# Storing 124 rows of the band product instead of 128 in the first window

## The chip, the cores and the metric

The kernel runs on one core of one Trainium2 chip. The metric is device time in microseconds, as the median of several executions; before the change it is 3301.04 us (three runs, 3295.79 to 3303.62).

## The reference, cut to what matters

The program computes three "triangle" layers and one mamba layer, each added to its input, on x of shape 1 x 256 x 256 x 32. The change touches the triangle layers. One of them computes:

```python
xn = _ln(x, norm_scale, norm_bias)
left = (xn @ Wl + bl) * mask * sigmoid(xn @ Wlg + blg)
right = (xn @ Wr + br) * mask * sigmoid(xn @ Wrg + brg)
out_gate = sigmoid(xn @ Wog + bog)
out = _banded_ingoing(left, right, 4)      # out[i, k, h] = sum over |d| <= 4 of left[i + d, i, h] * right[i + d, k, h]
out = _ln(out, out_norm_scale, out_norm_bias) * out_gate
return out @ Wo + bo
```

Row i of the band product needs rows i - 4 to i + 4 of `right`. The hidden size is 64, and there are 256 rows and 256 columns, all float32.

## The kernel before, in words

A layer runs as a list of steps (STEPS), the same in all three layers, that each engine walks in the same order; semaphores connect the engines. Three phases of a layer overlap. In the first, 32 units of x are normalised and projected to `right`, which SyncE stores from the tile ring (6 slots) to the HBM tensor right_factor (store_right, line 788), two stores of 256 KiB for each unit. In the second, the band product is made in 34 chunks q of four hidden channels each. GpSimd fetches a window of 128 rows of right_factor into rwin (`late` in the trace, three slots; load_window, line 1304, 512 KiB) and builds the banded left factor in lwin. TensorE multiplies (line 948) two tiles a chunk, t = 2q and 2q + 1. VectorE moves each from PSUM to vwin, three slots (line 1237). SyncE stores the slot to the HBM tensor band_out (v_dram; store_window, line 819). In the third phase SyncE loads band_out back (load_out, line 808), and the units are normalised, gated, projected and added to x.

Chunks 0 to 15 are the first window: rows 0 to 127 of `right`, in whose product the rows 124 to 127 lack neighbours. Chunks 16 to 31 are the second window, rows 120 to 247, of which rows 124 to 243 are stored. Chunks 32 and 33 are the corner, the last rows, and are stored to corner_out (line 823) through a pattern of 8 x 16 runs of 4 KiB.

The waits around the stores are these. VectorE, before it writes a vwin slot, waits until the store three chunks back has landed (line 1236). GpSimd fetches the window for chunk q when TensorE is done with chunk q - 3. SyncE works its queue in order: before the first load of band_out (load_out with n == 0) it waits for all stores of chunks 0 to 15, and behind that stand the last right_factor stores, for all of which GpSimd waits before it fetches chunk 16 (right_stored). A DMA's semaphore counts 16 when it has landed.

Of the kernel before, what the change touches and what calls it, by code (L numbers as in the profile page):

```python
# [5 lines left out]
P = 128  # L6
# [488 lines left out]
BAND = 4  # L495
# [13 lines left out]
def triangle_layers(nc, w, scratch, x3, shared):  # L509
# [4 lines left out]
    with ExitStack() as ctx:  # L514
# [107 lines left out]
        def band_bank(t):  # L622
            st = STEPS[tile_step[t]]
            j = st["band"].index(t)
            return (1, 7, 0)[j] if tile_step[t] < A3_STEP[0] else (7, 2, 3)[j]
# [151 lines left out]
        with nc.Block() as block:  # L777
            @block.sync
            def _(sp):
# [30 lines left out]
                def store_window(l, q):  # L810
                    slot = at[l, "chunk", q]
                    t = 2 * q + 1
                    for tt in (t - 1, t):
                        sp.wait_ge(free[band_bank(tt)], use[l, "band", tt])
                    if q < 32:
                        w_, hc = divmod(q, 16)
                        lo, hi = (0, P) if w_ == 0 else (BAND, P - BAND)
                        row = w_ * WIN_B
                        sp.dma_start(v_dram[row + lo:row + hi, HC * hc:HC * hc + HC, :].rearrange("j h k -> j (h k)"),
                                     vwin[lo:hi, slot, :]).then_inc(win_stored[slot], 16)  # L820
                    else:
                        c0 = HC * (q - 32)
                        sp.dma_start(bass.AP(corner_dram.tensor, corner_dram.offset + c0 * COLS,
                                             [[8 * COLS, 8], [HID * COLS, 16], [1, HC * COLS]]), vwin[:, slot, :]).then_inc(win_stored[slot], 16)
# [13 lines left out]
                for l in range(LAYERS):  # L838
                    if l > 0:
                        sp.wait_ge(full[3], use[l - 1, "y2", 2 * UNITS - 1])  # L840
                        sp.wait_ge(free[3], use[l - 1, "y2", 2 * UNITS - 1])
                    for dst, name in layer_loads:
                        sp.dma_start(dst[tuple(slice(None) for _ in dst.shape)], w[f"l{l}_{name}"]).then_inc(w_loaded, 16)
                    for s, st in enumerate(STEPS):
                        for n in STEPS[s + 1]["a3"] if s + 1 < len(STEPS) else ():
                            load_out(l, n)
                        for n in st["val1"]:
                            store_right(l, n)
                        for t in st["band"]:
                            if t % 2 == 1:  # L850
                                store_window(l, t // 2)
                        if l == LAYERS - 1:
                            if s == 60:
                                t = TILES - 1
                                sp.wait_ge(full[band_bank(t)], use[l, "band", t])
                                for dst, name in shared.weights:
                                    sp.dma_start(dst[tuple(slice(None) for _ in dst.shape)], w[name]).then_inc(shared.w_in, 16)
                            for n in st["bc3"]:
                                store_x(n)
                                if n == 15:  # L860
                                    sp.wait_ge(x_stored[0], 16 * 4 * UNITS)
                                    hand_over(0, 64)
                                    hand_over(64, P)
                                if n == 27:
                                    sp.wait_ge(x_stored[1], 16 * 4 * 12)
                                    hand_over(P, first_row(28, 0))
                                    hand_over(first_row(16, 1), 8 * 28)
# [650 lines left out]
```

## Time and profile before

| | |
|---|---|
| median of 3 runs | 3301.04 us |
| the profiled execution's own time | 3303.62 us |
| its span, first to last instruction | 3301.8 us |
| granted TensorE clock, mean | 0.936 |
| TensorE busy | 2664.9 us (81%) |
| VectorE busy | 2516.6 us (76%) |
| GpSimd busy | 1989.3 us (60%) |
| ScalarE busy | 1904.1 us (58%) |
| DMA queue of SyncE (q1) | 450.82 MB, 52.4% of 16 engines |
| DMA queue of GpSimd (q0) | 59.00 MB, 6.5% |
| band_out stores of 512 KB / of 480 KB | 48 / 48 |

Busy time is the time in which an engine executed instructions. The DMA share is the mean over 16 DMA engines of the time their packets took, so 1.00 means all sixteen are busy and 0.50 can mean eight of them or all for half of the time. A window is a stretch of the span given in microseconds from its start. The three triangle layers take about the first 1400 us, the mamba layer the rest.

### The profile page before, as it was taken

The numbers are of one execution on the slowest core, as the hardware profiler recorded it, in microseconds if no ns is written. First come the engines' busy times: TensorE is split into PE (matmuls) and PEld (weight loads), VectorE is DVE, ScalarE is ACT, GpSimd is POOL, SyncE is SP. The second block draws the span as 40 slices with busy tenths as digits, with TensorE's granted clock in tenths as the row PEclk, the third lists the DMA queues.
The fourth block names the chain that finished last, engine by engine and source line by source line (L and its number), as shares of the span: only waits on it lengthen the run. The fifth ranks groups of instructions, "written<-read, shape, count | busy, mean of one in ns | idle before, by whom it ended". The sixth has DMA issues, their size and how long they took to land.

```text
span 3301.8 us, 39492 instructions
## 1 busy us (share of the span) xinstructions
PE 2664.9 (81%) x12378; PEld 799.5 (24%) x12378; DVE 2516.6 (76%) x2227; ACT 1904.1 (58%) x2344; POOL 1989.3 (60%) x1216
## 2 busy tenths in 40 slices
PE   4888878888788875468888888887888888888886
PEld 1233122331223311122222222222222222222221
DVE  4555545555555443349999999999999999999998
ACT  2524545245462333276767777776777777676772
POOL 1444233442335420248787888878788887878886
PEclk9989989899899987779999999999999999999998
DMA  3588315883138855556767676776757676676865
GB/s 139 191 285 245 101 39 160 291 253 116 52 124 292 259 148 128 120 116 157 168 144 175 141 176 148 162 165 149 172 140 180 144 168 160 152 169 142 183 140 118
DMA packets 276832, 537.44 MB, mean 163 GB/s; under 512 B 60024, under 2 KB 171072, under 8 KB 275824
## 3 DMA queue, kind: packets, MB, share of 16 engines
q1 hardware_dynamic: 242208, 450.82, 52.4%
q0 software_dynamic: 17568, 59.00, 6.5%
q10 hardware_dynamic: 16944, 26.17, 3.2%
q8 instruction: 66, 1.08, 0.1%
q14 instruction: 46, 0.38, 0.0%
HBM read 396.55 MB, written 139.33 MB: 162 GB/s over the span
## 4 chain that ended last, share of the span: by engine, by line
issue 17%; PE 17%; DVE 16%; ACT 3%; DMA 2%; POOL 1%; DVEq 0%; ACTq 0%; POOLq 0%; SPq 0%
DVE m_pb L420 10%; PE m_pb L270 5%; PE m_py L253 5%; DVE m_hs L425 4%; PE m_misc L218 3%; PE m_misc L237 2%; ACT m_da L377 1%; DMA m_dtb<-dt_rows 1%; PE m_misc L224 1%; PE m_py L249 1%; DVE m_gated L407 1%; DMA dt_rows<-m_dt 1%; ACT m_xg L300 1%; POOL m_hs L451 0%; DVEq L424 0%
## 5 line engine op out<-in xcount | busy, mean ns | idle before, releaser
L451 POOL TENSOR_TENSOR m_hs<-m_hs,m_cs 128x1024 f32<-128x1024 f32 x512 | 1205.5, 2359 | 343.1 <-DVE m_hs L425 343.1
L425 DVE TENSOR_TENSOR_SCAN m_hs<-m_da,m_pb 128x1024 f32<-128x1024 f32 x512 | 1170.7, 2287 | 31.6 <-ACT m_da L377 6.5
L270 PE MATMUL m_pb<-m_dtx,late 64*128 64x512 f32 x2048 | 597.8, 649 | 217.7 <-DVE m_hs L425 217.2
L377 ACT ACTIVATE m_da<-m_dtb,m_a_neg 128x1020 f32<-128x1020 f32 x512 | 579.7, 1143 | 286.2 <-DMA m_dtb<-dt_rows 189.5
L420 DVE TENSOR_TENSOR m_pb<-m_pb,m_bs 128x1024 f32<-128x1024 f32 x512 | 620.5, 1212 | 33.6 <-PE m_pb L270 33.3
L253 PE MATMUL m_py<-m_hs,late 128*64 128x512 f32 x2048 | 566.3, 632 | 62.3 <-POOL m_hs L451 62.3
L1372 POOL TENSOR_TENSOR t_xc<-t_xc,big 128x512 f32<-128x512 f32 x96 | 119.2, 1266 | 409.4 <-DVE big L1278 409.4
L1148 ACT ACTIVATE t_sq<-t_bank 128x512 f32<-128x512 f32 x192 | 105.5, 595 | 371.1 <-PE t_bank L1013 370.7
L270 PEld LDWEIGHTS m_pb<-m_dtx,late 64*128 64x128 f32 x2048 | 168.0, 188 | 614.2 <-DVE m_hs L425 546.4
L1252 DVE SCALAR_TENSOR_TENSOR t_xc<-t_bank,t_vec,t_xc 128x512 f32<-128x512 f32 x96 | 72.1, 751 | 283.1 <-PE t_bank L967 283.1
L948 PE MATMUL t_bank<-late,t_lwin 128*128 128x256 f32 x816 | 226.1, 414 | 52.8 <-ACT big L1163 34.7
L1369 POOL TENSOR_TENSOR t_sq<-big 128x512 f32<-128x512 f32 x96 | 103.7, 1080 | 251.0 <-ACT big L1132 187.1
L1160 ACT ACTIVATE t_gate<-t_bank,t_small 128x512 f32<-128x512 f32 x192 | 121.6, 683 | 196.0 <-PE t_bank L957 191.9
L253 PEld LDWEIGHTS m_py<-m_hs,late 128*64 128x64 f32 x2048 | 103.0, 137 | 475.4 <-issue 301.0
L1270 DVE SCALAR_TENSOR_TENSOR t_tile<-t_bank,t_small,t_gate 128x512 f32<-128x512 f32 x192 | 135.2, 746 | 108.4 <-issue 76.4
L1237 DVE TENSOR_TENSOR t_vwin<-t_bank,t_mask_k 128x512 f32<-128x512 f32 x204 | 139.3, 689 | 99.7 <-PE t_bank L948 78.4
L1304 POOL DMA_DIRECT2D late<-right_factor x96 | 56.9, 593 | 236.4 <-PE t_bank L948 169.0
L948 PEld LDWEIGHTS t_bank<-late,t_lwin 128*128 128x128 f32 x816 | 150.3, 199 | 178.2 <-issue 108.4
L369 ACT COPY m_cs<-m_misc 128x512 f32<-128x512 f32 x128 | 68.7, 589 | 197.0 <-PE m_misc L237 197.0
L1013 PE MATMUL t_bank<-t_tile,t_center 64*64 64x512 f32 x768 | 132.5, 715 | 60.7 <-DMA t_tile<-band_out 60.7
L300 ACT ACTIVATE m_xg<-big,m_gn_bias,m_gn_scale 64x512 f32 (+1 forms) x128 | 163.7, 1279 | 2.0 <-issue 0.3
L1262 DVE TENSOR_TENSOR t_tile<-t_bank,t_gate 128x512 f32<-128x512 f32 x192 | 123.2, 683 | 50.3 <-ACT t_gate L1153 46.0
(152 smaller groups left out, 3670.8 us busy)
## 6 DMA issues: line engine op xcount, KB each, us to landing
m_dtb<-dt_rows SPq DMA_DIRECT2D x512, 512.0 KB, 6.1
late<-right_factor POOLq DMA_DIRECT2D x102, 512.0 KB, 5.4
right_factor<-t_tile SPq DMA_DIRECT2D x192, 256.0 KB, 2.9
t_tile<-band_out SPq DMA_DIRECT2D x183, 256.0 KB, 4.1
band_out<-t_vwin SPq DMA_DIRECT2D x48, 512.0 KB
band_out<-t_vwin SPq DMA_DIRECT2D x48, 480.0 KB
dt_rows<-m_dt ACTq DMA_DIRECT2D x64, 256.0 KB, 3.3
t_xc<-in_x_cm SPq DMA_DIRECT2D x4, 2048.0 KB, 14.6
```

What stands on the lines that cost most here:

```text
L253: m = nc.tensor.matmul(py[q][D * n:D * n + D, :], gather[:, dg, :], hs[:, s % H_RING, half(n)], start=False, stop=(dg == DG - 1), skip_gro ...
L270: m = nc.tensor.matmul(pb[s % 2][:, half(n)], spread[rows, dg, :], dtx[par][rows, half(q)], start=True, stop=True)
L300: m = nc.scalar.activation(xg[par][P // 4 * shift:P // 4 * shift + P // 2, q, :, first:first + T], xm[rows, :, bass.ds(SUB * k, SUB)].rear ...
L377: nc.scalar.activation(da[:, s % DA_RING, :, 1:T], dtb[s % DTB_RING][:, :].rearrange("p (r t) -> p r t", t=T)[:, :, 1:T], ACT.Exp, scale=a ...
L420: nc.vector.tensor_tensor(pb[s % 2][:, :], pb[s % 2][:, :], bs[q][:, :], ALU.mult).then_inc(u_done, 1)
L425: nc.vector.tensor_tensor_scan(hs[:, s % H_RING, :], da[:, s % DA_RING, :, :].rearrange("p r t -> p (r t)"), pb[s % 2][:, :], 0.0, ALU.mul ...
L451: nc.gpsimd.tensor_tensor(hs[:, s % H_RING, :], hs[:, s % H_RING, :], cs[q][:, :], ALU.mult).then_inc(hc_ready, 1)
L948: m = nc.tensor.matmul(bank[b][:, e * COLS:(e + 1) * COLS], lwin[:, slot, LROW * h + BAND:LROW * h + BAND + P], rwin[:, slot, h * COLS:(h ...
L1013: m = nc.tensor.matmul(bank[p][o:o + HID, :], center64[HID * hs:HID * hs + HID, HID * hs:HID * hs + HID], tile[HID * hs:HID * hs + HID, sl ...
L1237: nc.vector.tensor_tensor(vwin[:, slot, UNIT * j:UNIT * j + UNIT].rearrange("p (h k) -> p h k", k=COLS), bank[b][:, :].rearrange("p (h k) ...
L1262: nc.vector.tensor_tensor(tile[:, slot, :], bank[p][:, :], gate[:, at[l, "open", n, p], :], ALU.mult).then_inc(free[p], 1)
L1270: nc.vector.scalar_tensor_tensor(tile[:, at[key], :], bank[2 + p][:, :], bias[:, 1:2], gate[:, at[l, "sig", n, p], :], ALU.add, ALU.mult). ...
```

## The change

The bounds of the rows that one chunk of the first window stores: from rows 0 to 127 to rows 0 to 123. The rows 124 to 127 of band_out were written by both windows; now the second alone writes them.

```diff
@@ -814,7 +814,7 @@
                         sp.wait_ge(free[band_bank(tt)], use[l, "band", tt])
                     if q < 32:
                         w_, hc = divmod(q, 16)
-                        lo, hi = (0, P) if w_ == 0 else (BAND, P - BAND)
+                        lo, hi = (0, P - BAND) if w_ == 0 else (BAND, P - BAND)
                         row = w_ * WIN_B
                         sp.dma_start(v_dram[row + lo:row + hi, HC * hc:HC * hc + HC, :].rearrange("j h k -> j (h k)"),
                                      vwin[lo:hi, slot, :]).then_inc(win_stored[slot], 16)
```

P is 128 and BAND is 4. The order of instructions is the same on every engine; only the shape of 48 stores differs. SyncE's queue before, at the end of the first window's chunks in the first layer (right_factor and band_out are HBM tensors, t_tile and t_vwin SBUF; the last number is a count of equal rows):

```order
L819 DMA band_out<-t_vwin 128x1024
L788 DMA right_factor<-t_tile 128x2x256 x2
L819 DMA band_out<-t_vwin 128x1024 x2
L788 DMA right_factor<-t_tile 128x2x256 x4
L808 DMA t_tile<-band_out 128x2x256 x2
```

The same place of SyncE's queue in the changed kernel:

```order
L819 DMA band_out<-t_vwin 124x1024
L788 DMA right_factor<-t_tile 128x2x256 x2
L819 DMA band_out<-t_vwin 124x1024 x2
L788 DMA right_factor<-t_tile 128x2x256 x4
L808 DMA t_tile<-band_out 128x2x256 x2
```

Nothing moved: the stores stand where they stood, between the right_factor stores and ahead of the first loads, with 124 rows in place of 128.

## Rows read from the trace of the kernel before

**Rows 1.** Page, busy tenths in 40 slices of the span (82.5 us each)
```profile
PE   4888878888788875468888888887888888888886
DMA  3588315883138855556767676776757676676865
```

**Rows 2.** Timeline of SyncE's queue, first layer: start, duration, instruction
```profile
148.70 0.33 SPq L819 DMA_DIRECT2D band_out<-t_vwin  x1
...
155.73 0.33 SPq L819 DMA_DIRECT2D band_out<-t_vwin  x1
...
218.14 1.12 SPq L819 DMA_DIRECT2D band_out<-t_vwin  x2
219.99 4.26 SPq L788 DMA_DIRECT2D right_factor<-t_tile  x4
225.00 0.94 SPq L808 DMA_DIRECT2D t_tile<-band_out  x2
226.33 1.02 SPq L788 DMA_DIRECT2D right_factor<-t_tile  x2
```

**Rows 3.** Timeline of GpSimd, same place; idle time before and releaser in brackets
```profile
230.98 0.58 POOL L1304 DMA_DIRECT2D late<-right_factor  x1 [15.97 <-DMA right_factor<-t_tile]
```

**Rows 4.** Windows, the three stretches from first band_out store to first load
```profile
core 0: us, PE busy (x) PEld busy (x) DVE busy (x) ACT busy (x) POOL busy (x), PEclk, DMA share, GB/s
148.70:225.00 76.30, 64.65 (x376) 30.93 (x378) 45.47 (x68) 21.70 (x32) 34.98 (x36) 0.90 0.85 290
576.21:651.66 75.45, 64.33 (x370) 31.39 (x376) 45.45 (x68) 21.70 (x32) 35.02 (x36) 0.88 0.84 292
1000.88:1074.18 73.30, 62.06 (x370) 30.46 (x376) 45.29 (x68) 21.69 (x32) 35.03 (x36) 0.92 0.86 301
```

**Rows 5.** Waits in 148:225: us in total, times, longest
```profile
DVE t_vwin L1237 <- DMA band_out<-t_vwin: 7.2, 3, 3.7
```

**Rows 6.** DMA view of 148.7:225, traffic and issues by line
```profile
DMA packets 11464, 22.12 MB, mean 290 GB/s; under 512 B 1006, under 2 KB 7746, under 8 KB 11458
...
band_out<-t_vwin SPq DMA_DIRECT2D x16, 512.0 KB
late<-right_factor POOLq DMA_DIRECT2D x13, 512.0 KB, 7.0
right_factor<-t_tile SPq DMA_DIRECT2D x26, 256.0 KB, 4.9
```

**Rows 7.** Timeline of SyncE's queue, the two corner stores of the first layer
```profile
327.56 0.72 SPq L823 DMA_DIRECT2D corner_out<-t_vwin  x1
```

**Rows 8.** Windows, inside the first band_out store and a corner store
```profile
149.20:149.40 0.20, 0.20 (x4) 0.00 (x0) 0.00 (x0) 0.00 (x0) 0.00 (x0) 1.00 0.01 0
149.70:150.50 0.80, 0.80 (x4) 0.30 (x2) 0.61 (x2) 0.00 (x0) 0.00 (x0) 1.00 1.00 410
331.80:332.30 0.50, 0.50 (x4) 0.47 (x3) 0.17 (x1) 0.00 (x0) 0.00 (x0) 1.00 0.50 205
```

**Rows 9.** Windows of 5 us around the first gate, for the granted clock
```profile
200.00:205.00 5.00, 5.00 (x22) 1.84 (x22) 1.70 (x3) 0.00 (x0) 0.76 (x2) 0.50 0.43 168
...
220.00:225.00 5.00, 2.92 (x28) 1.15 (x30) 2.03 (x3) 1.57 (x3) 0.00 (x0) 0.84 0.87 318
225.00:230.00 5.00, 4.43 (x18) 0.84 (x10) 1.41 (x2) 0.24 (x1) 0.00 (x0) 0.50 0.89 281
230.00:235.00 5.00, 3.06 (x14) 0.64 (x16) 1.29 (x2) 2.10 (x4) 3.98 (x4) 0.50 0.95 289
...
240.00:245.00 5.00, 5.00 (x46) 1.32 (x44) 1.76 (x3) 0.99 (x2) 2.22 (x2) 1.00 0.60 178
```

## The prediction

> **What bounds the kernel now.** I read the views from coarse to fine. The page's slices come first [rows 1]: the three triangle layers fill the first seventeen slices or so (about 1400 us). In each, the DMA line climbs to 8 for two slices, with TensorE at 8 or 9 beside it. The rest, the mamba layer, issues no store of the changed line. So only the stretch in each layer in which line 819 runs for the first window matters.
>
> The queue of SyncE in layer 0 shows that stretch [rows 2]: the first store of band_out leaves at 148.70, the last pair at 218.14, and at 225.00 come the first loads of band_out. In the code SyncE waits ahead of those loads, at n == 0, for every store of chunks 0 to 15. After them stand the right_factor stores of 226.33, for which GpSimd waits before it fetches the second window at 230.98 [rows 3]. The moment of 225.00 is a gate: whatever delays the last of the sixteen stores delays the rest of the layer, and the next layer starts from it. The three stretches last 76.30, 75.45 and 73.30 us [rows 4].
>
> Their DMA engines are busy for 84 to 86% at about 290 to 301 GB/s [rows 4]. VectorE already waits three times for an old band_out store, 7.2 us in all, before it may overwrite a vwin slot [rows 5]. TensorE is 64.65 us busy in 76.30 [rows 4], so both bound it; there is little room for more work on any DMA engine.
>
> **The change.** Nothing moves in the order of any engine; 48 stores (16 in each of three layers) have 124 rows of 4 KiB where they had 128. No compute instruction and no wait is added or removed. Two things follow.
>
> First, fewer bytes: 16 x 16 KiB = 0.26 MB out of 22.12 MB in the stretch [rows 6], 1.2%. If nothing else changed, the busy share of 0.85 would fall by 0.01, under 1 us a layer, and under 2.7 us in all.
>
> Second, how a transfer is split over the 16 DMA engines. The first store of the stretch has the queues nearly to itself: from 149.70 to 150.50 the share is 1.00 at 410 GB/s, which is 25.6 GB/s for each of 16 engines. The store of the corner (line 823), issued at 327.56 [rows 7], reads the same 128 partitions but writes through a pattern whose outermost size is 8. From 331.80 to 332.30 the share is 0.50 at 205 GB/s: again 25.6 GB/s an engine, but eight engines [rows 8]. So the outermost size can confine a transfer to fewer engines, and each engine is no faster for it. I read this as equal shares: as many engines, up to 16, as divide the outermost size. 128 gives 16 engines with 8 rows; 120 (the second window) gives 15 with 8; 124 is 4 x 31, so it gives 4 engines with 31 rows each. The row shows 8 for 8, not 4 for 124; that step is my reading and gets a chance below.
>
> The Trainium skill says the same in a rule, on its page "DMA: Bandwidth & Descriptors" (section "Why a DMA increments its semaphore by 16 and not by 1"): the number of engines is the largest up to 16 that divides the slowest dimension of both patterns, and for DMAs issued by SyncE or ScalarE they are the lowest-numbered ones. The corner row agrees with its first half; no row here tells which engines they are. By the first half alone the cost could be spread over all sixteen (rival 2); by both halves it is my forecast.
>
> **The sum.** If all sixteen stores of a stretch use the same four engines, these carry:
> - stores: 16 x 31 x 4096 B = 2.03 MB an engine (before: 16 x 8 x 4096 B = 0.52 MB)
> - loads of right_factor: 13 x 512 KiB / 16 = 0.43 MB, and stores of right_factor: 26 x 256 KiB / 16 = 0.43 MB, counts from [rows 6].
>
> In all 2.88 MB an engine where it was 1.38. The price of a byte has two bounds. Undisturbed it is 25.6 GB/s [rows 8], and 2.88 MB take 112.7 us. In the whole stretch it is 290 GB/s over 0.85 x 16 busy engines, 21.3 GB/s [rows 4], and they take 135.4 us. I take the stores at the fast price, since they dominate and meet less traffic (2.03 MB, 79.4 us), and the rest at the slow one (0.85 MB, 40.0 us): 119.4 us. To this come an estimated 2 us ahead of the first byte and behind the last (issued at 148.70, the first store still shows a share of 0.01 in 149.20:149.40 [rows 2, 8]), and an estimated 3 us in which the four engines have nothing queued: the second store comes only at 155.73 [rows 2], after the first needs 31 x 0.16 = 5 us, and later gaps close because up to three stores are outstanding. That gives 124.4 us from first store to gate, against 76.30, 75.45 and 73.30: +48.1, +49.0 and +51.1, together +148 us.
>
> Nothing hides it. The vwin ring has three slots: VectorE waits in band() for the store three chunks back, TensorE behind it for the bank, GpSimd for TensorE, so compute is paced by the stores. The twelve other engines have room, but a load or right_factor store has landed only when its share on the four has. What compute waits for today inside the stretch disappears under the new wait and is not a gain of its own. After the gate the work is the same. TensorE's clock there stays as it was: the granted clock is already 0.50, the lower level of 1.2 GHz, in 225:230 and 230:235, after a lull of TensorE before the gate [rows 9], so a longer lull costs little more; I take 0, with up to 5 us a layer either way since the level can differ from stretch to stretch (0.50 in 200:205, 1.00 in 240:245 [rows 9]).
>
> Against the profiled execution's 3303.62 us (span 3301.8) this is 3452 us; the median of the three runs is 2.6 us lower, so the forecast is **3449 us**. Its own range, from the two prices (112.7 with no extra, +113 in all; 135.4 with the 5 us, +196 in all) is 3414 to 3497.
>
> **Rivals.**
> 1. The split stays even enough (15 engines with 8 rows and one with 4, or rows dealt out to 16): then only the 1.2% of bytes remain, the time is 3298 to 3301, and the change is not slower. It decides if the number of engines need not divide 124. Against it speaks the corner row; for it, that this row has 8 and no odd size. In a sentence of its own: the same page and section of the Trainium skill names such a split, partitions rounded up per engine, for some copies issued by GpSimd; these are issued by SyncE. Chance 0.08.
> 2. Four engines, but other ones each time, so the load evens out. Then only latency grows: a store takes 5 us of data where it took 8 x 0.16 = 1.3, 3.7 us more. The ring wait that already occurs three times a stretch [rows 5] grows by that, and the gate comes at most that much later: 4 x 3.7 = 15 us a layer, 3346 us. No row speaks for or against. Chance 0.06.
> 3. The stores serialise: the queue of SyncE is one, and if it stalls on four full engines the right_factor stores and with them VectorE's tile ring stall too, so stores don't overlap compute. Each chunk then costs 5 us of data, 1.3 us around it and today's mean of 76.30/16 = 4.8: 178 us a stretch, +102 a layer, 3607 us. Against it: SyncE's issues stay short for most of today's busy stretch, and three slots allow overlap [rows 2]. Chance 0.05.
>
> **Numbers.** The forecast has 0.81. A run of this kernel can tell 0.2%, 6.6 us, from no change. Rival 1 is within that, with a small part faster: faster 0.02, same 0.06, slower 0.92. The range for all: 3400 to 3505, the forecast's own, somewhat widened for the clock (5 us a layer either way); rivals 1 to 3 lie outside.
>
> **What the new profile would show.** In 148.7 to the gate: DMA share near 0.45 (four engines nearly full, twelve at 0.3), rate near 22 MB / 124 us = 175 GB/s; the last store to the first load of band_out no longer close together; VectorE waiting for band_out some tens of us a layer; all of the added time in three stretches, none after 1400 us of today's span. Landing of right_factor stores and loads rises above today's 4.9 and 7.0 us [rows 6]. The forecast is wrong if the DMA share stays near 0.85 and the gate at 225 (rival 1), if the rate falls only slightly (rival 2), or if four engines are far from full between stores (rival 3), seen as a share well below 0.4.

## The result and the profile after

The change makes the kernel slower: 3429.26 us in the median (3426.34 to 3430.45, four runs) against 3298.41 us (3291.10 to 3303.62, four runs), a ratio of 1.040 with a 95% interval of 1.0384 to 1.0417. That is 131 us more; the forecast was 148 more, 3449 us, and the range 3400 to 3505.

| | before | after |
|---|---|---|
| span of the profiled execution | 3301.8 us | 3433.5 us |
| granted TensorE clock, mean | 0.936 | 0.919 |
| first store to gate, layers 1, 2, 3 | 76.30, 75.45, 73.30 us | 120.34, 115.94, 118.80 us |
| gate to the first store of the next layer | 351.2, 349.2 us | 350.6, 350.6 us |
| third gate to the end | 2227.6 us | 2228.5 us |
| data moved | 537.44 MB | 536.66 MB |

All of the time lies in the three stretches: 44.0 + 40.5 + 45.5 = 130.0 us of the 131.7 by which the span grew. The same two lines of the page as in [rows 1], in slices of 85.8 us, show the DMA line no longer reaching 8 in any layer:

```profile
PE   5867878668877686547888888888888888888886
DMA  3657423667206575555767575757576757676764
```

The windows of the three stretches, with the same columns as [rows 4]:

```profile
core 0: us, PE busy (x) PEld busy (x) DVE busy (x) ACT busy (x) POOL busy (x), PEclk, DMA share, GB/s
148.74:269.08 120.34, 77.87 (x380) 34.47 (x380) 46.94 (x70) 21.70 (x32) 34.98 (x36) 0.74 0.55 183
619.63:735.57 115.94, 72.76 (x380) 32.97 (x380) 46.55 (x70) 21.69 (x32) 35.04 (x36) 0.78 0.56 189
1086.19:1204.99 118.80, 75.66 (x380) 34.38 (x380) 46.83 (x70) 21.70 (x32) 35.00 (x36) 0.75 0.56 187
```

The share fell from 0.85 to 0.55 and the rate from 290 to 183 GB/s, while the data in the stretch is the same to 1%. The other engines did the same work in more time. TensorE's 64.65 us became 77.87 because the granted clock in the stretch fell from 0.90 to 0.74, with pauses between its bursts. There is no sign that this costs anything: the four engines of the stores have work almost all the time (from 155 to 268 no window of 1 us has a share below 0.22, and four full engines alone are 0.25).

What fills the time is seen best inside the stretch, between two groups of stores (SyncE's queue, then windows again):

```profile
195.18 1.91 SPq L819 DMA_DIRECT2D band_out<-t_vwin  x1
...
209.68 1.92 SPq L819 DMA_DIRECT2D band_out<-t_vwin  x2
```

```profile
197.00:207.00 10.00, 5.39 (x22) 2.00 (x22) 2.66 (x4) 0.00 (x0) 1.02 (x2) 0.50 0.26 104
222.00:228.00 6.00, 4.80 (x14) 2.00 (x22) 2.66 (x4) 0.00 (x0) 0.46 (x1) 0.50 0.26 103
```

A share of 0.26 at 103 to 104 GB/s is four engines at about 26 GB/s each, close to the rate of one engine in [rows 8]. No store is issued between 197.09 and 209.68, and one store has 5 us of data for four engines. The plateau lasts 10 us, which at 104 GB/s is 1.04 MB, the data of two stores. On different engines the two would have filled eight; they filled four for twice the time, so they are the same four.

Only the first store of a stretch moves otherwise. Until the next DMAs of SyncE follow at 154.46 it is alone, with the share of four engines but about half of the plateau's rate:

```profile
149.50:153.50 4.00, 3.71 (x26) 1.27 (x23) 1.98 (x3) 0.69 (x1) 1.60 (x3) 1.00 0.24 55
```

The windows at the same place of the other two layers show 52 and 71 GB/s, where in the kernel before the first store of the first layer ran at 410 [rows 8]. Why it is slow stays open.

SyncE's queue answers [rows 2]:

```profile
148.74 0.33 SPq L819 DMA_DIRECT2D band_out<-t_vwin  x1
...
155.77 0.27 SPq L819 DMA_DIRECT2D band_out<-t_vwin  x1
...
252.95 2.10 SPq L819 DMA_DIRECT2D band_out<-t_vwin  x2
255.10 7.96 SPq L788 DMA_DIRECT2D right_factor<-t_tile  x4
269.08 0.98 SPq L808 DMA_DIRECT2D t_tile<-band_out  x2
270.10 0.98 SPq L788 DMA_DIRECT2D right_factor<-t_tile  x2
```

The gate is at 269.08 where it was at 225.00. The traffic and landing times answer [rows 6], on the window 148.74:269.08:

```profile
DMA packets 11366, 22.00 MB, mean 183 GB/s; under 512 B 827, under 2 KB 7712, under 8 KB 11360
...
band_out<-t_vwin SPq DMA_DIRECT2D x16, 496.0 KB
late<-right_factor POOLq DMA_DIRECT2D x13, 512.0 KB, 7.7
right_factor<-t_tile SPq DMA_DIRECT2D x26, 256.0 KB, 12.1
```

The bystanders suffer: a right_factor store of 128 even rows lands after 12.1 us instead of 4.9; its share on the four engines stands in SyncE's queue behind the 31 rows of band_out. Window loads, from GpSimd's queue, only go from 7.0 to 7.7. The waits that answer [rows 5] follow: VectorE waits eight times for an old store instead of three, and TensorE behind it (the last of these lines is the kernel before, in 148:225).

```profile
DVE t_vwin L1237 <- DMA band_out<-t_vwin: 35.0, 8, 6.7
PE t_bank L985 <- DVE t_vwin L1237: 30.6, 10, 6.3
```

```profile
PE t_bank L985 <- DVE t_vwin L1237: 8.3, 7, 3.3
```

After the gate the chain of [rows 3] is unchanged, the first fetch of the second window coming 6.1 us behind the gate (before 6.0):

```profile
275.20 0.58 POOL L1304 DMA_DIRECT2D late<-right_factor  x1 [36.65 <-DMA right_factor<-t_tile]
```

### The profile page after: what moved, and what is told of

Same layout as the page of the kernel before. It is cut to its first block, busy times and chain, and to the rows that moved or that the text cites. A ratio compares the mean times of both kernels' runs of the same rounds, so it can differ in the third digit from the quotient of the medians.

```text
span 3433.5 us, 39492 instructions
## 1 busy us (share of the span) xinstructions
PE 2695.1 (78%) x12378; PEld 807.8 (24%) x12378; DVE 2517.5 (73%) x2227; ACT 1903.8 (55%) x2344; POOL 1988.5 (58%) x1216
## 2 busy tenths in 40 slices
DMA packets 276064, 536.66 MB, mean 156 GB/s; under 512 B 59448, under 2 KB 170496, under 8 KB 275056
## 4 chain that ended last, share of the span: by engine, by line
PE 19%; issue 17%; DVE 16%; POOL 1%; ACT 1%; DVEq 0%; DMA 0%; POOLq 0%; SPq 0%; ACTq 0%
DVE m_pb L420 11%; PE m_pb L270 6%; PE m_py L253 6%; DVE m_hs L425 5%; PE m_misc L218 3%; PE m_misc L237 2%; PE m_misc L224 1%; DVE m_gated L407 1%; PE m_py L249 1%; POOL m_hs L451 1%; DVEq L424 0%; DMA m_dtb<-dt_rows 0%; DVE m_fin L435 0%; POOL m_dt L467 0%; POOL m_sp_v L460 0%
## 5 line engine op out<-in xcount | busy, mean ns | idle before, releaser
L420 DVE TENSOR_TENSOR m_pb<-m_pb,m_bs 128x1024 f32<-128x1024 f32 x512 | 620.5, 1212 | 34.1 <-PE m_pb L270 33.3
L948 PE MATMUL t_bank<-late,t_lwin 128*128 128x256 f32 x816 | 236.5, 427 | 60.6 <-ACT big L1163 35.4
```

Source lines behind the costliest of these rows:

```text
L420: nc.vector.tensor_tensor(pb[s % 2][:, :], pb[s % 2][:, :], bs[q][:, :], ALU.mult).then_inc(u_done, 1)
L948: m = nc.tensor.matmul(bank[b][:, e * COLS:(e + 1) * COLS], lwin[:, slot, LROW * h + BAND:LROW * h + BAND + P], rwin[:, slot, h * COLS:(h ...
```

## The experiments

All runs compare with the kernel before on the same chip, whose medians there were 3296 to 3297 us. "Stretch" is the time from the first band_out store to the gate, the mean over the layers; it is 75.0 us before and 118.4 after. For engines, rows and prices see the table behind the fifth run.

**126 rows.**

```diff
-                        lo, hi = (0, P) if w_ == 0 else (BAND, P - BAND)
+                        lo, hi = (0, 126) if w_ == 0 else (BAND, P - BAND)
```

> The stores of the first window have 126 rows. Theory (equal shares: the number of engines is the largest up to 16 that divides the rows): 14 engines with 9 rows each, so the fullest engine carries 9 rows a store instead of 8, 16 x 9 x 0.16 = 23 us of stores and 33 us of other traffic in a stretch of 75 us: no change, 3293 to 3305 us. Rival (anything that is not a multiple of 16 or 8 rows falls to a few engines, 124 being one such case): 3400 us or more.

Measured: 3312.64 us, ratio 1.0048 (1.0035 to 1.0061). Not a few engines: the rival is out, and so is any account by which 124 is slow for leaving the multiples of 16. The theory's "no change" missed by a little. The first stretch took 81.34 us, the mean was 79.1:

```profile
145.53:226.87 81.34, 65.35 (x376) 31.61 (x378) 45.40 (x68) 21.70 (x32) 35.01 (x36) 0.88 0.81 273
```

**125 rows.**

```diff
-                        lo, hi = (0, P) if w_ == 0 else (BAND, P - BAND)
+                        lo, hi = (0, 125) if w_ == 0 else (BAND, P - BAND)
```

> The stores of the first window have 125 rows, one more than the change. Theory: 125 = 5 x 25, five engines with 25 rows. A stretch is then 16 x 25 x 0.16 = 64 us of stores, 33 us of other traffic and 5 us at the ends, 102 us against a mean of 75 before: +27 us a layer, +82 in all, 3380 us; faster than the change though it moves more bytes. During the stretch the DMA rate shows plateaus near 128 GB/s (5 x 25.6) instead of 103. Rival (odd counts are slow in another way, or the four engines come from the size of the transfer): the same as the change, 3429, or slower.

Measured: 3402.68 us, ratio 1.0311 (1.0284 to 1.0338), 106 us more than before and 27 less than the change, although it moves one row more. The windows of its first stretch and of a part of it:

```profile
148.26:257.71 109.45, 74.73 (x380) 34.36 (x380) 47.33 (x70) 21.72 (x32) 35.00 (x36) 0.79 0.62 201
193.00:197.00 4.00, 0.97 (x1) 0.49 (x2) 1.28 (x2) 0.00 (x0) 0.00 (x0) 0.50 0.32 129
```

129 GB/s at a share of 0.32 is five engines. The size of the loss was off: +82 expected, +106 measured, a stretch of 108.4 us instead of 102.

**124 rows, as 112 and 12.**

```diff
-                        lo, hi = (0, P) if w_ == 0 else (BAND, P - BAND)
-                        sp.dma_start(v_dram[row + lo:row + hi, ...], vwin[lo:hi, slot, :]).then_inc(win_stored[slot], 16)
+                        for lo, hi in (((0, 112), (112, 124)), ((4, 124),))[w_]:
+                            sp.dma_start(v_dram[row + lo:row + hi, ...], vwin[lo:hi, slot, :]).then_inc(win_stored[slot], 16)
```

The edit is shortened; with it, the counts for which VectorE and the gate wait rise to two landed stores a chunk.

> The same 124 rows as the change, as two stores of 112 rows (16 engines, 7 rows each) and 12 rows (12 engines, 1 row each). Theory: no engine carries more than 8 rows a store, so the time is that of the kernel before, 3298 within 7 us, with 48 more DMA issues of 0.35 us on SyncE off the path. Rival (the lost time comes from leaving rows 124 to 127 out of the first window, or from reading an odd part of the partitions): 3429.

Measured: 3312.22 us, ratio 1.0040 (1.0016 to 1.0064). The same rows and bytes as the change, and 115 us of its 131 are gone: the way the rows are split makes the loss, not what is stored. Its stretches are near those of before (mean 76.9):

```profile
146.54:224.17 77.63, 65.50 (x370) 31.64 (x376) 45.80 (x68) 21.70 (x32) 35.01 (x36) 0.89 0.85 280
```

The remaining 16 us (13 by the ratio), like the 16 of the run with 126 rows, were not expected; what they are stays open.

**Every fourth store with 124 rows.**

```diff
-                        lo, hi = (0, P) if w_ == 0 else (BAND, P - BAND)
+                        lo, hi = (0, P - BAND if hc % 4 == 0 else P) if w_ == 0 else (BAND, P - BAND)
```

> Only every fourth store of the first window has 124 rows (4 of 16 a layer). Theory of capacity (the cost is the work queued on the four fullest engines): they carry 12 x 8 + 4 x 31 = 220 rows, 35 us, with 33 us of other traffic and 5 at the ends 73 us, just under the 75 us of before, so 0 to +15 us in all, 3298 to 3313 us. Rival of latency (each store of 124 rows costs by itself, by its late landing): a quarter of the change's +131, 3331 us.

Measured: 3343.60 us, ratio 1.0142 (1.0120 to 1.0163), +47 us for twelve stores. My theory of capacity alone is refuted: it allowed 15. The rival of latency missed too, with 33. On average a store costs 3.9 us, about the 23 x 0.16 = 3.7 us by which the data of its fullest engine takes longer. VectorE's wait for old stores in the first stretch is 22.0 us where it was 7.2 [rows 5], in four waits; the 14.8 us more are most of the 15.9 by which this stretch grew (92.22 us):

```profile
DVE t_vwin L1237 <- DMA band_out<-t_vwin: 22.0, 4, 9.4
```

So even a stretch whose four engines have work for less than its length pays, by waits for single late stores three chunks later. That three slots don't absorb the delay because the queues are already deep at a share of 0.85 is likely, but not shown.

**Four parts of 31 rows.** In the edit of the third run the list for the first window is ((0, 31), (31, 62), (62, 93), (93, 124)).

> The same 124 rows, issued as four stores of 31 rows each (31 is prime, so one engine each). Theory with the second half of the rule (always the lowest-numbered engines): all four go to one engine, which carries 124 rows a chunk: 16 x 124 x 0.16 = 317 us of stores and 38 us of the rest, against a mean of 75 before: +280 us a layer, about 4140 us, with plateaus of 26 GB/s. Rival (each DMA takes the next free engines): the four stores run side by side, 31 rows on each of four engines, as the change: 3429 us, or less if they spread over all sixteen.

Measured: 4107.34 us in one run, against an expected 4140. The stretches take 343.7 and 343.9 us in the first two layers. The windows of the first, and of two microseconds in it:

```profile
147.53:491.21 343.68, 88.91 (x380) 39.49 (x380) 46.57 (x70) 21.78 (x32) 34.91 (x36) 0.58 0.19 65
232.00:234.00 2.00, 0.00 (x0) 0.00 (x0) 0.00 (x0) 0.00 (x0) 0.00 (x0) 0.50 0.06 27
```

27 GB/s at a share of 0.06 is one engine of sixteen, with four DMAs a chunk queued. (Alone at the start, in 150:152, the first chunk's four show 16 GB/s at 0.06, slow like the first store of the change.) A DMA issued by SyncE therefore doesn't take the next free engines. With the plateau of the change this settles that the engines are always the same ones; which numbers they have, no view shows.

The Trainium skill's rule ("DMA: Bandwidth & Descriptors", section "Why a DMA increments its semaphore by 16 and not by 1"), the largest number up to 16 that divides the rows, and the lowest-numbered engines for SyncE, gives 4 engines for 124 rows, 5 for 125 and 1 for 31; the plateaus of 103, 129 and 27 GB/s agree.

The runs with stores of different evenness, side by side. The last column is the stretch less the stores' data on the fullest engine (16 stores x rows x 0.16 us):

| kernel | rows on the fullest engine | stretch | total | stretch less its stores |
|---|---|---|---|---|
| before | 8 | 75.0 us | | 54.5 us |
| 126 rows | 9 | 79.1 us | +16 us | 56.1 us |
| 125 rows | 25 | 108.4 us | +106 us | 44.4 us |
| 124 rows | 31 | 118.4 us | +131 us | 39.0 us |
| 4 x 31 rows | 124 | 343.8 us | +811 us | 26.4 us |

A sum "stores plus a constant" is good to some 15% only: what everything else adds shrinks as the few engines dominate. The last 26.4 is too low, because a row took a little less than 0.16 us there: stores and the 0.85 MB of other traffic are 8.98 MB in 343.8 us, 26.1 GB/s, and at that rate 32.5 us are left beside the stores.

**An extra store that only the gate waits for.**

```diff
                                      vwin[lo:hi, slot, :]).then_inc(win_stored[slot], 16)
+                        if q < 16 and q % 4 == 0:
+                            sp.dma_start(v_dram[P + 2:P + 94, HC * hc:HC * hc + HC, :].rearrange("j h k -> j (h k)"),
+                                         xc[0:92, BAND:BAND + HC * COLS]).then_inc(extra, 16)
```

> The kernel before (128 rows), and behind every fourth store of the first window one more store of 92 rows (four engines, 23 rows each, what a store of 124 rows adds to its four fullest engines) from a tile that is constant then to rows of band_out that the second window overwrites later; only the gate waits for it. Theory of queues (the cost is what the rows ahead in the queues of those four engines delay): as the run with every fourth store of 124 rows, 3335 to 3345 us. Rival of latency (the cost is the late landing of the store itself, for which VectorE waits): nobody waits for this one, 3298 to 3305 us.

Measured: 3316.92 us, ratio 1.0062 (1.0041 to 1.0084), +20 us. Neither theory's number: the queues' delay of others makes 20 of the 47 us, and the rest, by subtraction, fits the late landing of the store itself. The first stretch, and from its DMA view the landing of right_factor stores (before 4.9 us) and the extra stores:

```profile
145.65:226.69 81.04, 64.10 (x370) 31.49 (x376) 45.33 (x68) 21.70 (x32) 34.98 (x36) 0.89 0.84 291
```

```profile
right_factor<-t_tile SPq DMA_DIRECT2D x26, 256.0 KB, 5.5
band_out<-t_xc SPq DMA_DIRECT2D x4, 368.0 KB
```

**Issued by GpSimd, with 124 and with 128 rows.** In both, the sixteen stores of a layer's first window move from SyncE's queue to GpSimd's, with semaphores of their own, behind the loads that GpSimd issues in the same step.

```diff
+                def store_first(l, q):
+                    ...                       # slot, and the wait for VectorE's two copies
+                    g_.dma_start(v_dram[0:124, HC * q:HC * q + HC, :].rearrange("j h k -> j (h k)"),
+                                 vwin[0:124, slot, :]).then_inc(first_stored[slot], 16)
```

> 124 rows, and the sixteen stores of the first window are issued by GpSimd instead of SyncE, one step's loads later. Theory 1 (a DMA from GpSimd deals rows out rounded up, 8 to fifteen engines and 4 to the last): the time of the run with 128 rows from GpSimd within 10 us, no plateau at 103 GB/s. Theory 2 (equal shares on GpSimd too): 70 to 130 us above that run, with plateaus at 103 GB/s, or less if its four engines rotate.

> 128 rows as in the kernel before, issued by GpSimd instead of SyncE: the control for the run with 124 rows from GpSimd. 16 more issues of 0.6 us a layer on GpSimd, which now also waits for VectorE's copies before it fetches the next windows: 3300 to 3360 us.

Measured: 3338.51 us with 124 rows (1.0128, 1.0090 to 1.0166) and 3326.56 us with 128 (1.0092, 1.0055 to 1.0128), two runs each. Moving the stores to GpSimd costs 30 us. Trimming them there adds 12 (expected: within 10), where the intervals overlap, instead of 131. The DMA views of 150:230, first with 124 rows, then with 128:

```profile
DMA packets 9435, 19.61 MB, mean 245 GB/s; under 512 B 813, under 2 KB 5936, under 8 KB 9431
...
band_out<-t_vwin POOLq DMA_DIRECT2D x14, 496.0 KB, 6.3
```

```profile
DMA packets 10341, 20.81 MB, mean 260 GB/s; under 512 B 834, under 2 KB 6751, under 8 KB 10335
...
band_out<-t_vwin POOLq DMA_DIRECT2D x15, 512.0 KB, 5.1
```

A landing takes 6.3 us against 5.1, and the mean rate is 245 against 260 GB/s. On four engines the data alone would take 3.7 us more. That they are more than four, and not another four each time, the first store shows, issued at 149.23; in 150:152.6 GpSimd's queue (q0) is the only one that moves data:

```profile
DMA packets 140, 0.50 MB, mean 191 GB/s; under 512 B 19, under 2 KB 19, under 8 KB 140
q0 software_dynamic: 140, 0.50, 72.5%
```

The whole store (0.51 MB) passes in 2.6 us at a mean share of 0.725; four engines can't exceed 0.25. The Trainium skill's exception in the same section, that some copies issued by GpSimd deal their rows out rounded up over sixteen engines, agrees with this. The exact split of rows was not seen.

**The same unevenness in the second window.** In the edit of the third run the lists are ((0, 128),) for the first window and ((4, 96), (96, 124)) for the second.

> First window as before (128 rows). Each store of the second window, 120 rows on fifteen engines, is issued as 92 rows (4 engines, 23 each) and 28 rows (14 engines, 2 each), so the fullest engines carry 25 rows as with 125 rows in the first window, which cost 106 us. Theory (the cost depends on the slack of the stretch: there a chunk comes every 5 to 7.5 us, a third slower than in the first window): 16 x 25 x 0.16 = 64 us of stores and some 1.1 MB of the rest, 43 to 52 us, in the 105 us from the gate to the corner: +10 to +25 a layer, 3325 to 3370 us. Rival (each uneven store costs the same wherever it stands): 3400 us.

Measured: 3375.64 us, ratio 1.0233 (1.0205 to 1.0261), +80 us. The first stretches stay as before (75.4, 72.9 and 73.8 us). 25 rows cost 80 us here and 106 in the first window: slack of the stretch matters, but less than the sum of queued work said (+30 to +75). Part of the 80 may be the second store a chunk, for the run with 112 + 12 rows cost 16 us with an even split; a run with this window split evenly is missing.

**Stores of x one, two and four steps later.** Reading the tail of the third layer I saw TensorE wait there for loads of band_out that stand in SyncE's queue behind stores of x, for each of which SyncE waits for GpSimd. The edit leaves 128 rows, and defers those stores by D steps:

```diff
-                            for n in st["bc3"]:
+                            due = list(STEPS[s - D]["bc3"]) if s >= D else []
+                            if s == len(STEPS) - 1:
+                                due = [n for x in STEPS[s - D:] for n in x["bc3"]]
+                            for n in due:
                                 store_x(n)
```

> The kernel before, and in the third layer SyncE issues the stores of x, for which it waits for GpSimd, one step later, so that the loads of band_out behind them leave first. If those loads are held up by SyncE's order (TensorE waits 55.6 us for them after the gate of the third layer): 3260 to 3295 us. Rival (the tiles they load into come free only then, so order doesn't matter): 3298 within 7 us.

> As the run before, two steps later. If SyncE's order holds the loads: 3250 to 3290 us, unless the hand-over to the mamba layer, which now also starts later, takes it back (up to 3 us a step). Rival: 3298 within 7 us.

> As the run before, four steps later. The loads are then free of the stores; the hand-over starts later by up to four steps, some 5 to 10 us back at the end: 3250 to 3300 us. Rival: 3298 to 3310 us.

Measured: 3254.78 us (0.9871, 0.9853 to 0.9888), 3257.53 us (0.9888, 0.9870 to 0.9906) and 3246.50 us (0.9853, 0.9835 to 0.9870). The order of SyncE's queue held the loads; one step and four steps gained more than their ranges (3260 and 3250 us at the lowest) said, and most of the gain came with the first step. The last beats the kernel before by 49 us and the changed one by 183. SyncE's queue in the tail, before:

```profile
1221.40 4.48 SPq L830 DMA_DIRECT2D x_layer<-t_xc  x8
1225.92 2.00 SPq L808 DMA_DIRECT2D t_tile<-band_out  x4
1237.57 3.65 SPq L830 DMA_DIRECT2D x_layer<-t_xc  x8
1241.27 2.01 SPq L808 DMA_DIRECT2D t_tile<-band_out  x4
```

and with four steps (here 1206.71 is a place of the same kind):

```profile
1206.71 6.70 SPq L808 DMA_DIRECT2D t_tile<-band_out  x4
1213.46 4.87 SPq L830 DMA_DIRECT2D x_layer<-t_xc  x8
1218.38 5.94 SPq L808 DMA_DIRECT2D t_tile<-band_out  x4
1224.37 3.80 SPq L830 DMA_DIRECT2D x_layer<-t_xc  x8
```

Before, SyncE sat idle 10 us between a pair of loads and the next stores; now loads and stores follow one another. TensorE's waits for the loads in 1150:1400, before and with four steps (line 1016 is line 1013 before):

```profile
PE t_bank L1013 <- DMA t_tile<-band_out: 53.0, 10, 25.2
```

```profile
PE t_bank L1016 <- DMA t_tile<-band_out: 21.6, 2, 17.8
```

The hand-over didn't take it back: the last step, SyncE's final loads for the mamba layer, starts at 1340.69, against 1398.05 before. Of these 57 us 5 lie ahead of the third gate, where the edit changes nothing (1069.12 against 1074.18).

```profile
1398.05 5.32 SPq L835 DMA_DIRECT2D big<-x_layer  x8
```

```profile
1340.69 5.18 SPq L835 DMA_DIRECT2D big<-x_layer  x8
```

## Why the prediction was right or wrong

- **Where the bound is, and the gate.** Right. The whole loss is in the three stretches; behind the gates nothing changed by more than 1.4 us.
- **Equal shares: 124 rows on four engines.** Shown, by the plateaus at 103 (124 rows), 129 (125) and 27 GB/s (31), and by 112 + 12 rows, which took away 115 of 131 us. Rival 1 is out.
- **The same four engines.** Shown by the plateau with several stores outstanding, and by the four stores of 31 rows on one engine. Rival 2 is out.
- **The sum.** The mechanism was right and what stands beside the stores mis-sized. The forecast had 124.4 us a stretch; 118.4 was measured, 6 us less, 18 in all, of which 17 show in the medians. Beside the stores' 79.4 us it had 45 us: 40.0 for the 0.85 MB of other traffic, priced at 21.3 GB/s from a stretch with all sixteen engines busy, and 5 of ends and gaps. The runs left 39.0 for both together. The likely term is the price of the traffic: at 25.6 GB/s it is 33.3 + 5 = 38.3. Of the 5 us, the 3 in which the four engines would have nothing queued didn't occur as told: the first store was still moving when the next DMAs came, at 55 GB/s instead of 103, which loses 4 x (1 - 55/103) = 1.9 us in that window. And the same fast price was too low with 25 rows, where 44.4 us were left, and my expectation missed by 6 us a stretch. What is left depends on how far the few engines dominate, and a price from one balance of the queues doesn't carry over to another.
- **"Compute is paced by the stores", the engines full to the gate.** Right in direction, too simple. If full queues alone decided, twelve uneven stores of 48 would have cost at most 15 us. They cost 47, of which the extra stores, for which only the gate waits, show 20; the late landing of the store itself gets the rest by subtraction. Sixteen in a row cost 2.7 us a store, four apart 3.9, which fits delays that partly overlap when they follow one another. Of rival 3 this much is seen: right_factor stores landed after 12.1 us, and SyncE's four issues ahead of the gate took 7.96 us instead of 4.26; but a stretch took 118, not 178 us.
- **The clock.** Taken as 0 after the gate, which held. The three windows that answer [rows 9] show 0.50, 0.50 and 0.77 where before there were 0.50, 0.50 and 0.80:

```profile
269.00:274.00 5.00, 2.14 (x8) 0.61 (x8) 0.00 (x0) 0.14 (x1) 0.00 (x0) 0.50 0.78 240
274.00:279.00 5.00, 3.06 (x16) 0.48 (x16) 1.29 (x2) 2.21 (x4) 3.76 (x4) 0.50 0.94 284
279.00:284.00 5.00, 4.48 (x22) 1.37 (x23) 0.84 (x2) 2.71 (x5) 2.72 (x3) 0.77 0.65 223
```

- **What the profile would show.** I wrote a share near 0.45 and 175 GB/s; it was 0.55 and 183. My own terms, four engines full and twelve at 0.3, make 0.475; measured, the twelve were at 0.40. The rate follows from the bytes and the time; the share goes by how long packets took, which I had only for the balanced case. The other signs came: VectorE's waits (35.0 us), the longer way from the last store to the first load (16 us, before 7), the later landings.

## What to carry to other kernels

Before trimming rows from a DMA, look at what divides the new count: 124 rows instead of 128 saved 0.15% of the kernel's data and cost 4%, because four engines carried what sixteen had. If rows must go, split the store into parts that divide well (112 + 12 here), and look for the sign in a trace: a DMA share that stands at a small number of sixteenths (0.25 here) while DMAs are outstanding, mostly with a rate at that many times 25.6 GB/s. And read each in-order queue for waits that stand ahead of work that is already due; that was worth 49 us here, for four lines.

## What the hardware showed that I had not expected

- Uneven stores make the even ones behind them in the same queue land late. The right_factor stores, 128 rows each, went from 4.9 to 12.1 us, and to 18.8 with parts of 31 rows, where one engine was full and the mean share was 0.19. So a transfer lands with its last share. Loads from GpSimd's queue went from 7.0 to 7.7 us and, with parts of 31, to 6.9: they hardly suffered.
- One uneven store in four, in a stretch with a DMA share of 0.85, costs on average all of its extra transfer time (3.9 us measured, 3.7 us of data), although three slots lie between a store and its reuse.
- 126 rows, and 112 + 12 rows, cost 16 us each, 0.4 to 0.5%, where by equal shares the fullest engine carried one row more or none.
- A store of 124 rows that had its four engines to itself moved at 55 GB/s; with others queued the four made 103.
